# Dispatching tokens to expert slots by a scatter, with the residual kept in the output for adding scatters

## The chip, the cores and the metric

The kernel runs on one core of a Trainium2 chip, one launch, fp32 inputs and outputs in DRAM. The metric is the device time in microseconds of that core, the median of several runs. Engines are named as in the profile: PE is the matrix engine (PEld its weight loads), DVE the vector engine, ACT the scalar engine, POOL the GpSimd engine, SP the sync engine, which here only issues transfers.

## The reference, cut to what matters

The input is two batches of 2048 tokens of width 128, 4096 tokens in all. A first half (layer norm, linear attention, MLP) gives the residual stream `x`, called x1 below. What the change touches is the second half:

```
h   = layernorm(x) * (1 + cb) + sb
logits = h @ Wg; probs = softmax(logits)            # 8 experts
top_idx = top 512 tokens of each expert             # capacity
tok2exp = the best expert among those that took the token (or the argmax)
out_e  = gate[:, None] * (gelu(h @ W1[e]) @ W2[e])  # W1 128x256, W2 256x128
x = x + gb * sum_e out_e                            # gate is prob for tok2exp, else 0
```

Each token belongs to exactly one expert, so the rows can be sorted by expert and each expert multiplied with its own rows only.

## The kernel before, in words

Tokens are held in 32 tiles of 128 (token 16p+t of a batch is in partition p). The attention half runs in 8 groups of 4 tiles until about 118 us; a search for the thresholds of the experts runs on DVE, ACT and PE until about 151 us. POOL forms h, called h2, by token in `rows2[:, 1]` meanwhile (L380, L381). The last 4 tiles (one group, "dense") are not sorted: PE computes all 8 experts on them (`d_up` L843, `d_down` L853, ACT L574 and L578), and DVE picks (L1437). The other 28 tiles, 3584 tokens, are sorted by expert into 3584 slots of 28 tiles.

The steps of the sorted part, with their lines:

- DVE gets each token's slot, `posi` (L1340), then builds one-hot tiles (L1358 to L1361). PE multiplies them (L917), which inverts the map; DVE sums the result to `gidx`, the token of each slot (L1369, semaphore `slots_done`). DVE works out the expert of each of 35 items (`eid`, L1382), one-hots for the weights (L1386, L1388), and ten gate rows (L1395). Then it waits for PE's weight matmuls (`p_weights`, L961, 28 of them) and copies their result (L1401 to L1403).
- SP stores x1 and h2 of each group side by side into a table in DRAM, 1 KB per token (L240 to L245), then loads the experts' W1, 128 KB an item, in a ring of four (L251). At item 14 SP first waits for the dense result and stores it to the output (L255).
- POOL waits for the stores and `slots_done` and issues 28 indirect gathers (L406), one for each tile of slots: 128 rows of 1 KB from the table. Each has a semaphore of its own.
- For each tile PE waits for its gather and transposes the h2 half (L932), ACT copies it back (L620). Then come 35 items, one per pair of expert and tile that meet: PE up (L943), ACT gelu (L624), PE down (L952), DVE scales (L1417) and adds the result to the x1 half of the gathered rows (L1425). PE works as up(i+1), transpose(i+3), down(i). Between items DVE does a gate row (L1395) and, for items 1 to 11, the dense group's steps (L1431 to L1446). PE's first down waits for two small memsets of DVE (L1449, semaphore `y_free`).
- POOL, after its gathers, issues 28 indirect scatters of 512 byte rows to the output (L409). Scatter t waits until min(t + 8, 35) items are summed, as then tile t is complete whatever the split. SP waits for all of them at the end (L258).

The order of each engine's work is written out by hand; each engine runs its list in order, held by semaphores.

Of the kernel before, what the change touches and what calls it, by code (L numbers as in the profile page):

```python
# [8 lines left out]
ALU = mybir.AluOpType  # L9
# [3 lines left out]
P = 128  # L13
# [4 lines left out]
TB = L // P  # L18
# [22 lines left out]
SOFT = (((0, slice(0, TB)), (1, slice(0, TB - 2 * GT))), ((1, slice(TB - 2 * GT, TB)),))  # L41
SOFT_TILES = ((0, NT - 2 * GT), (NT - 2 * GT, NT))
LOW = 1 << HALF
BIG = 8193
# [3 lines left out]
def build(nc, x, Wq, Wm, W1, W2, g1, b1, g2, b2, Wg, EW1, EW2, c, wmod, table, out):  # L48
    with ExitStack() as ctx:
# [98 lines left out]
        def bf16_pairs(words, *dims):  # L148
# [10 lines left out]
        ecmp = take("feat", NI * E).rearrange("p (j e) -> p j e", e=E)  # L159
        row = rows2[:, :, :, :].rearrange("p a t d -> p (a t d)").rearrange("p (k c) -> p k c", c=2 * D)  # L160
        xt = x_sb
# [18 lines left out]
            lmax exp2 probs prt_ready counts totals keys low_ready klo_ready over_ready sover_ready thr_bits thr_ready rsum_ready base_ready  # L180
            tab_done h2t_done acounts
            rank_ready rbase_ready slot_ready hi_ready inv_ready ohw_ready slots_done items_done
# [4 lines left out]
        w_loaded = [sem(f"w_loaded{k}") for k in range(RW)]  # L187
        gathered = [sem(f"gathered{k}") for k in range(R)]
        scattered = sem("scattered")

        block = ctx.enter_context(nc.Block())

        def experts_of(engine, i):
            _, values = nc.values_load_multi_w_load_instructions(eid[0:1, i:min(i + RQ, NI)], engines=[engine])
            return [nc.s_assert_within(v, max(0, k - NP + 1), min(k, E - 1),
                                       skip_runtime_bounds_check_because="a piece's expert is counted from the experts' ends on the chip and"
                                                                         " lies between these for any input")
                    for k, v in enumerate(values, i)]

        def y2_bank(g):  # L200
# [18 lines left out]
        @block.sync  # L219
        def _(sp):  # L220
            xv = x.rearrange("b (p t) d -> b p t d", p=P)
            tv = table.rearrange("(b p t) c -> b p t c", b=B, p=P)
            sp.dma_start(bgroup(x_sb, 0), xv[0, :, 0:GT, :]).then_inc(ld_x[0], 16)
            sp.dma_start(wmod_sb[:, :], wmod).then_inc(S["ld_mod"], 16)
            weights = [(wm[:, :], Wm), (w1[:, :], W1), (w2[:, :, :], W2.rearrange("(k p) d -> p k d", p=P))]
            weights += [(rows[:, k, :], r.partition_broadcast(P)) for k, r in enumerate((g1, b1, g2, b2))]
            for g in range(1, G):
                t0 = g % GB * GT
                sp.dma_start(bgroup(x_sb, g), xv[g // GB, :, t0:t0 + GT, :]).then_inc(ld_x[g], 16)
                if g == 1:  # L230
                    sp.dma_start(wq[:, :], Wq).then_inc(S["ld_wq"], 16)
                for dst, src in weights[2 * (g - 3):2 * (g - 2)] if g >= 3 else ():
                    sp.dma_start(dst, src).then_inc(S["ld_attn"], 16)
            for k in range(2):
                sp.dma_start(ew[:, :, k * D:(k + 1) * D], EW2.rearrange("e (k p) d -> k p e d", p=P)[k]).then_inc(S["ld_moe"], 16)
            sp.dma_start(w1d[:, :, :], EW1.rearrange("e d f -> d e f")).then_inc(S["ld_w1d"], 16)
            for g in range(G):
                t0 = g % GB * GT
                sp.wait_ge(S["x1_done"], g + 1)
                sp.dma_start(tv[g // GB, :, t0:t0 + GT, D:2 * D], bgroup(x_sb, g)).then_inc(S["tab_done"], 16)  # L240
                if g < DG:
                    sp.wait_ge(S["h2t_done"], g + 1)
                    sp.dma_start(tv[g // GB, :, t0:t0 + GT, 0:D], bgroup(h2, g)).then_inc(S["tab_done"], 16)
                else:
                    sp.dma_start(tv[g // GB, :, t0:t0 + GT, 0:D], bgroup(x_sb, g)).then_inc(S["tab_done"], 16)  # L245
            sp.wait_ge(S["items_done"], 1)
            for i in range(NI):
                e = sp.value_load(eid[0:1, i:i + 1], min_val=0, max_val=E - 1)
                if i >= RW:
                    sp.wait_ge(S["up_ready"], i - RW + 1)  # L250
                sp.dma_start(wcur[:, i % RW:i % RW + 1, :], EW1[bass.ds(e, 1), :, :].rearrange("e d f -> d e f"))\  # L251
                  .then_inc(w_loaded[i % RW], 16)
                if i == NP // 2:
                    sp.wait_ge(S["out_d"], 1)
                    sp.dma_start(out.rearrange("b (p t) d -> b p t d", p=P)[B - 1, :, TB - GT:TB, :], bgroup(x_sb, DG))\  # L255
                      .then_inc(S["stored_d"], 16)
            sp.wait_ge(S["stored_d"], 16)
            sp.wait_ge(scattered, 16 * NP)  # L258
# [3 lines left out]
        def _(gp):  # L262
# [138 lines left out]

            gp.wait_ge(S["tab_done"], 16 * 2 * G)
            gp.wait_ge(S["slots_done"], 1)

            def gather(t):
                gp.indirect_dma_start(row[:, t, :], None, table[:, :], bass.IndirectOffsetOnAxis(gidx[:, t:t + 1], 0)).then_inc(gathered[t], 16)  # L406

            def scatter(t):
                gp.indirect_dma_start(out.rearrange("b l d -> (b l) d"), bass.IndirectOffsetOnAxis(gidx[:, t:t + 1], 0),  # L409
                                      row[:, t, D:2 * D], None).then_inc(scattered, 16)  # L410

            for t in range(NP):
                gather(t)
            for t in range(NP):
# [223 lines left out]
        def _(te):  # L638
# [291 lines left out]
            def p_xt(t):  # L930
                te.wait_ge(gathered[t], 16)
                te.transpose((pT, pF)[t % 2][:, 0:P], row[:, t, 0:D], ident[:, :]).then_inc(S["xt_ready"], 1)  # L932

# [24 lines left out]
            def p_weights(h):  # L958
# [4 lines left out]
                mm.then_inc(S["inv_ready"], 1)  # L963

            p_xt(0)
            p_weights(0)
            e_now = p_up(0)
            p_xt(1)
            p_xt(2)
            p_weights(1)  # L970
            for i in range(NI):
# [8 lines left out]
        def _(dve):  # L980
# [347 lines left out]
            for b in range(B):  # L1328
# [10 lines left out]
            link(dve.tensor_tensor(flat_e(place), flat_e(place), flat_e(oh), ALU.mult))  # L1339
            link(dve.tensor_reduce(posi[:, :].rearrange("p (b t) -> p b t", b=B), place[:, :, :, :].rearrange("p e b t -> p b t e"),  # L1340
                                   AX.X, ALU.add))
            dve.tensor_scalar(loi[:, :], posi[:, :], P - 1, None, ALU.bitwise_and)
# [61 lines left out]
            dve.wait_ge(S["slots_done"], 1)  # L1404


# [14 lines left out]
            def add_row(i, k):  # L1421
                dve.wait_ge(S["y_free"], i + 3)
                if i:
                    dve.wait_ge(S["sum_done"], i)
                dve.tensor_tensor(row[:, bass.ds(k, 1), D:2 * D], row[:, bass.ds(k, 1), D:2 * D], yw[:, i % 4:i % 4 + 1, :], ALU.add)\  # L1425
                   .then_inc(S["sum_done"], 1)
# [58 lines left out]
```

## Time and profile before

| | us |
|---|---|
| median of 3 runs | 277.49 (276.37 to 279.21) |
| the profiled execution, its own time | 277.27 |
| its span, from first to last instruction | 275.5 |
| PE busy | 191.9 (70%), mean granted clock 0.83 |
| DVE busy | 178.7 (65%) |
| POOL busy | 129.4 (47%) |
| ACT busy | 123.6 (45%) |

The span begins with the first instruction. The profiled execution's own time is 1.77 us more than its span, and 0.22 us under the median. Times of a timeline or a chain are microseconds from the span's start. The end of a PE row is modelled; what waits for it shows when it was really over.

### The profile page before, as it was taken

How to read it: one execution, taken by the hardware profiler on the slowest of the kernel's cores; microseconds unless marked ns; L12 is line 12 of the kernel's file. 1: busy time of each engine (PE TensorE's matmuls, PEld its weight loads, DVE VectorE, ACT ScalarE, POOL GpSimd, SP SyncE). 2: the span in 40 equal slices, each digit the busy share in tenths (PEclk: the TensorE clock that was granted, in tenths of full speed). 3: DMA queues.
4: the chain of work that ended last, by engine and by line, in shares of the span. 5: the costliest groups of instructions: out<-in, count | busy, mean ns of one | idle time of the engine just before them, and what ended most of it. 6: DMA issues, size and time to landing. Idle time of an engine off the chain costs nothing.

```text
span 275.5 us, 4426 instructions
## 1 busy us (share of the span) xinstructions
PE 191.9 (70%) x1151; PEld 150.6 (55%) x1151; DVE 178.7 (65%) x668; ACT 123.6 (45%) x394; POOL 129.4 (47%) x207
## 2 busy tenths in 40 slices
PE   0978989796799786797666989460204994878730
PEld 0546769576578665663443666450105974868620
DVE  2889979999977667988898789500001994433340
ACT  2178964474779786448768334010001341332210
POOL 7757203143455447307980003777750036555552
PEclk9999999999979999555757799955555899897985
DMA  6790000001000000002664000543330324433310
GB/s 206 210 322 27 2 1 2 0 0 39 2 0 1 2 1 0 0 0 79 190 193 114 0 2 19 174 116 115 114 95 26 90 88 146 125 115 115 118 38 29
DMA packets 22009, 20.09 MB, mean 73 GB/s; under 512 B 2464, under 2 KB 19360, under 8 KB 21984
## 3 DMA queue, kind: packets, MB, share of 16 engines
q1 hardware_dynamic: 19328, 14.29, 17.8%
q0 software_dynamic: 2240, 5.51, 6.5%
q8 instruction: 10, 0.16, 0.3%
q14 instruction: 15, 0.12, 0.2%
q10 hardware_dynamic: 416, 0.01, 0.1%
HBM read 13.51 MB, written 6.29 MB: 72 GB/s over the span
## 4 chain that ended last, share of the span: by engine, by line
DVE 39%; PE 26%; another core or an unknown queue 12%; POOL 7%; issue 6%; ACT 3%; DMA 2%; DVEq 1%; POOLq 1%; SPq 0%
DVE x_sb L1136 6%; DVE scr L1277 6%; PE pQ L952 5%; PE pH L943 5%; DVE bn L991 3%; POOL yr L278 3%; DVE t L1088 2%; POOL rs L278 2%; PE pQ L658 2%; POOL out_dram L409 2%; DVE x_sb L1089 2%; DVE rows L999 2%; DVE scr L1395 1%; DMA x_sb<-in_L_attn_x_dram 1%
## 5 line engine op out<-in xcount | busy, mean ns | idle before, releaser
L409 POOL DMA_INDIRECT out_dram<-rows,gidx x28 | 28.2, 1008 | 37.7 <-DVE rows L1425 31.9
L406 POOL DMA_INDIRECT rows<-table_dram,gidx x28 | 27.2, 973 | 33.2 <-DVE gidx L1369 24.9
L952 PE MATMUL pQ<-ew,u 128*128 (+1 forms) x140 | 25.9, 314 | 22.0 <-DVE dig L1449 15.8
L624 ACT ACTIVATE u<-pH 128x256 f32<-128x256 f32 x35 | 13.3, 385 | 52.3 <-PE pH L943 35.4
L943 PE MATMUL pH<-x_sb,hid 128*128 (+1 forms) x140 | 26.6, 321 | 12.7 <-issue 9.1
L952 PEld LDWEIGHTS pQ<-ew,u 128*128 128x128 f32 x140 | 21.5, 219 | 25.2 <-ACT u L624 16.5
L943 PEld LDWEIGHTS pH<-x_sb,hid 128*128 128x128 f32 x140 | 22.1, 225 | 14.2 <-issue 13.9
L1417 DVE SCALAR_TENSOR_TENSOR t<-pQ,wslot,scr 128x128 f32<-128x128 f32 x35 | 12.3, 351 | 26.2 <-PE pQ L952 24.7
L1401 DVE COPY inv<-pL 128x105 f32<-128x105 f32 x1 | 0.3, 270 | 32.9 <-remote 32.9
L356 POOL TENSOR_TENSOR scr<-feat,z 128x512 f32<-128x512 f32 x8 | 9.6, 1201 | 23.0 <-DVE z L1115 23.0
L511 ACT ACTIVATE sqj<-pQ 128x128 bf16<-128x128 f32 x60 | 15.7, 277 | 4.9 <-PE pQ L759 2.4
L528 ACT ACTIVATE rows<-x_sb,nm,rs 128x128 f32<-128x128 f32 x30 | 12.4, 483 | 11.0 <-DVE nm L1129 10.7
L278 POOL TENSOR_TENSOR rs<-ve,neghalf 128x4 f32<-128x4 f32 (+1 forms) x17 | 16.6, 977 | 1.4
L277 POOL TENSOR_SCALAR ve<-mv 128x4 f32<-128x4 f32 (+1 forms) x17 | 3.4, 202 | 28.9 <-DVE mv L994 26.4
L991 DVE BATCH_NORM_STATS2 bn<-x_sb 128x6 f32<-128x128 f32 x60 | 13.0, 279 | 5.0 <-DMA x_sb<-in_L_attn_x_dram 4.8
L1136 DVE SCALAR_TENSOR_TENSOR x_sb<-scr,yr,x_sb 128x128 f32<-128x128 f32 x28 | 11.1, 455 | 7.4 <-POOL yr L278 7.4
L765 PE MATMUL pH<-qT,mall 128*128 128x512 f32 x32 | 15.8, 617 | 0.0
L776 PEld LDWEIGHTS pQ<-w,hid 128*128 128x128 f32 x112 | 13.6, 192 | 3.4 <-issue 3.4
L759 PE MATMUL pQ<-mall,qT 128*128 128x128 f32 x64 | 9.8, 301 | 7.9 <-DVE scr L1119 7.9
L278 POOL TENSOR_TENSOR yr<-yv,neghalf 128x8 f32<-128x8 f32 x8 | 13.5, 1692 | 0.7
L759 PEld LDWEIGHTS pQ<-mall,qT 128*128 128x128 f32 x64 | 8.6, 208 | 9.4 <-issue 6.4
L776 PE MATMUL pQ<-w,hid 128*128 128x128 f32 x112 | 13.6, 275 | 0.0
(316 smaller groups left out, 535.5 us busy)
## 6 DMA issues: line engine op xcount, KB each, us to landing
hid<-in_L_ffn_W_dram SPq DMA_DIRECT2D x35, 128.0 KB
table_dram<-x_sb SPq DMA_DIRECT2D x9, 256.0 KB, 2.9
x_sb<-in_L_attn_x_dram SPq DMA_DIRECT2D x8, 256.0 KB, 5.0
table_dram<-rows SPq DMA_DIRECT2D x7, 256.0 KB, 2.3
ew<-in_L_ffn_W_dram SPq DMA_DIRECT2D x2, 512.0 KB, 9.4
w1d<-in_L_ffn_W_dram SPq DMA_DIRECT2D x1, 1024.0 KB, 10.5
rows<-table_dram,gidx POOLq DMA_INDIRECT x28
out_dram<-rows,gidx POOLq DMA_INDIRECT x28
```

What stands on the lines that cost most here:

```text
L278: return gp.tensor_tensor(dst, tmp, neghalf[:, 0:width], ALU.pow)
L406: gp.indirect_dma_start(row[:, t, :], None, table[:, :], bass.IndirectOffsetOnAxis(gidx[:, t:t + 1], 0)).then_inc(gathered[t], 16)
L409: gp.indirect_dma_start(out.rearrange("b l d -> (b l) d"), bass.IndirectOffsetOnAxis(gidx[:, t:t + 1], 0), row[:, t, D:2 * D], None).then_ ...
L511: last = act.activation(sqj[:, g % 2, k * GT + t, :], (y2_bank(g) if k else pQ0)[:, t * D:(t + 1) * D], ACT.Square, accum_out=ssq[:, g % R ...
L759: mm = te.matmul(pQ0[:, t * D:(t + 1) * D], qT[:, g % 2, t * P:(t + 1) * P], mall[:, b, 0:D], start=True, stop=True)
L765: mm = te.matmul(pH[f][:, :], mall[:, b, D + f * P:D + (f + 1) * P], qT[:, g % 2, :], start=True, stop=True)
L776: mm = te.matmul(y2_bank(g)[:, t * D:(t + 1) * D], hid[:, g % 2, f, t * P:(t + 1) * P], w2[:, f, :], start=(f == 0), stop=(f == 1))
L943: mm = te.matmul(pH[i % 2][:, f * P:(f + 1) * P], wcur[:, i % RW, f * P:(f + 1) * P], xt[:, bass.ds(i - e, 1), :], start=True, stop=True)
L952: mm = te.matmul(pQ[i % 2][:, 0:D], eh[:, i % 2, f * P:(f + 1) * P], ew[:, bass.ds(e, 1), f * D:(f + 1) * D], start=(f == 0), stop=(f == 1))
L991: last = dve.bn_stats(bn[:, g, t, :], x_sb[:, g * GT + t, :])
L1136: last = dve.scalar_tensor_tensor(x1, u[:, t, :], yr[:, g % RY, n + t:n + t + 1], x1, ALU.mult, ALU.add)
L1277: last = dve.tensor_scalar(junk[:, j, :], keys, cur[:, k, j:j + 1], None, ALU.is_lt, ALU.add, accum_out=cnt[:, j:j + 1])
```

## The change

The slots are used the other way round, and the residual takes another road.

- SP stores x1 alone, straight to the output, for the seven sorted groups; h2 is not stored, and the dense group is stored only when finished, as before.
- POOL waits for `posi` (a new semaphore on L1340), not for `gidx`, and issues 28 indirect scatters ("dispatch"): tile t of h2, by token, 512 byte rows, from SBUF to the slots in DRAM. They share one semaphore, `dispatched`.
- SP, after the first four weight loads, waits for all 28 dispatches and issues seven plain loads of four tiles of slots each (256 KB) to `row`. PE's transpose t waits for load t // 4.
- DVE, after its copies of the weights, waits for all dispatches too, clears `yacc` (28 tiles, 3584 fp32 a partition, where h2 stood) and adds items into it. PE's `p_weights` run ahead of the first transpose.
- The final scatters send `yacc` and add it to what the output holds (`compute_op=ALU.add`).

```diff
-            for g in range(G):
+            for g in range(DG):
                 sp.wait_ge(S["x1_done"], g + 1)
-                sp.dma_start(tv[g // GB, :, t0:t0 + GT, D:2 * D], bgroup(x_sb, g)).then_inc(S["tab_done"], 16)
-                if g < DG:
-                    sp.wait_ge(S["h2t_done"], g + 1)
-                    sp.dma_start(tv[g // GB, :, t0:t0 + GT, 0:D], bgroup(h2, g)).then_inc(S["tab_done"], 16)
-                else:
-                    sp.dma_start(tv[g // GB, :, t0:t0 + GT, 0:D], bgroup(x_sb, g)).then_inc(S["tab_done"], 16)
+                sp.dma_start(ov[g // GB, :, t0:t0 + GT, :], bgroup(x_sb, g)).then_inc(S["out_set"], 16)
             sp.wait_ge(S["items_done"], 1)
             for i in range(NI):
                 e = sp.value_load(eid[0:1, i:i + 1], min_val=0, max_val=E - 1)
+                if i == RW:
+                    sp.wait_ge(dispatched, 16 * NP)
+                    for k in range(NP // CHUNK):
+                        sp.dma_start(row[:, k * CHUNK:(k + 1) * CHUNK, :], slots[k * CHUNK * P:(k + 1) * CHUNK * P, :]
+                                     .rearrange("(k p) d -> p k d", p=P)).then_inc(loaded[k], 16)
...
-            gp.wait_ge(S["tab_done"], 16 * 2 * G)
-            gp.wait_ge(S["slots_done"], 1)
+            gp.wait_ge(S["h2t_done"], DG)
+            gp.wait_ge(S["out_set"], 16 * DG)
+            gp.wait_ge(S["posi_ready"], 1)
...
-            def gather(t):
-                gp.indirect_dma_start(row[:, t, :], None, table[:, :], bass.IndirectOffsetOnAxis(gidx[:, t:t + 1], 0)).then_inc(gathered[t], 16)
+            def dispatch(t):
+                gp.indirect_dma_start(slots, bass.IndirectOffsetOnAxis(posi[:, t:t + 1], 0), h2[:, t, :], None).then_inc(dispatched, 16)
...
             def scatter(t):
                 gp.indirect_dma_start(out.rearrange("b l d -> (b l) d"), bass.IndirectOffsetOnAxis(gidx[:, t:t + 1], 0),
-                                      row[:, t, D:2 * D], None).then_inc(scattered, 16)
+                                      yacc[:, t, :], None, compute_op=ALU.add).then_inc(scattered, 16)
             for t in range(NP):
-                gather(t)
+                dispatch(t)
+            gp.wait_ge(S["slots_done"], 1)
...
             def p_xt(t):
-                te.wait_ge(gathered[t], 16)
-                te.transpose((pT, pF)[t % 2][:, 0:P], row[:, t, 0:D], ident[:, :]).then_inc(S["xt_ready"], 1)
+                te.wait_ge(loaded[t // CHUNK], 16)
+                te.transpose((pT, pF)[t % 2][:, 0:P], row[:, t, :], ident[:, :]).then_inc(S["xt_ready"], 1)
...
+            p_weights(0)
+            p_weights(1)
             p_xt(0)
-            p_weights(0)
             e_now = p_up(0)
             p_xt(1)
             p_xt(2)
-            p_weights(1)
...
             dve.wait_ge(S["slots_done"], 1)
+            dve.wait_ge(dispatched, 16 * NP)
+            link(dve.memset(yacc[:, :, :], 0.0))
...
-                dve.tensor_tensor(row[:, bass.ds(k, 1), D:2 * D], row[:, bass.ds(k, 1), D:2 * D], yw[:, i % 4:i % 4 + 1, :], ALU.add)\
+                dve.tensor_tensor(yacc[:, bass.ds(k, 1), :], yacc[:, bass.ds(k, 1), :], yw[:, i % 4:i % 4 + 1, :], ALU.add)\
                    .then_inc(S["sum_done"], 1)
```

## Rows read from the trace of the kernel before

**Rows 1.** The page's part 4, shares of the chain that ended last, by engine

```profile
DVE 39%; PE 26%; another core or an unknown queue 12%; POOL 7%; issue 6%; ACT 3%; DMA 2%; DVEq 1%; POOLq 1%; SPq 0%
```

**Rows 2.** The chain in order of time (start, duration, what), 150 to 276 us

```profile
161.58 0.61 DVE posi L1340
...
168.24 0.12 DVE gidx L1369
...
173.46 2.72 DVE scr L1395 x10
176.18 32.92 another core or an unknown queue
209.12 0.28 DVE inv L1401
```

**Rows 3.** Timeline of POOL's indirect transfers: start, duration, what, idle before

```profile
169.25 1.47 POOL L406 DMA_INDIRECT rows<-table_dram,gidx  x1 [24.95 <-DVE gidx L1369]
171.03 0.97 POOL L406 DMA_INDIRECT rows<-table_dram,gidx  x1 [0.30 <-issue]
...
203.78 0.95 POOL L406 DMA_INDIRECT rows<-table_dram,gidx  x1 [0.30 <-issue]
224.35 1.48 POOL L409 DMA_INDIRECT out_dram<-rows,gidx  x1 [19.62 <-DVE rows L1425]
226.13 1.44 POOL L409 DMA_INDIRECT out_dram<-rows,gidx  x1 [0.30 <-issue]
...
268.41 0.97 POOL L409 DMA_INDIRECT out_dram<-rows,gidx  x1 [0.30 <-issue]
269.68 0.97 POOL L409 DMA_INDIRECT out_dram<-rows,gidx  x1 [0.30 <-issue]
```

**Rows 4.** Timeline of all engines, 176 to 212 us

```profile
180.48 1.44 PE L961 MATMUL pL<-featT 128*128 128x105 bf16 x14
...
181.72 1.18 PE L943 MATMUL pH<-x_sb,hid 128*128 128x128 f32 x4
...
182.90 0.42 PE L932 MATMUL pT<-ident,rows 128*128 128x128 f32 x1
...
183.12 1.45 PE L961 MATMUL pL<-featT 128*128 128x105 bf16 x14
...
192.28 0.27 ACT L620 COPY x_sb<-pF 128x128 f32<-128x128 f32 x1 [11.24 <-remote]
...
209.12 0.27 DVE L1401 COPY inv<-pL 128x105 f32<-128x105 f32 x1 [32.94 <-remote]
209.18 0.39 ACT L624 ACTIVATE u<-pH 128x256 f32<-128x256 f32 x1 [13.83 <-remote]
...
210.12 1.20 PE L952 MATMUL pQ<-ew,u 128*128 128x128 f32 x4 [15.78 <-DVE dig L1449]
```

**Rows 5.** Busy time in stretches (PE, PEld, DVE, ACT, POOL, clock, DMA share, GB/s)

```profile
163.00:176.00 13.00, 10.75 (x88) 7.93 (x86) 12.52 (x50) 4.15 (x7) 5.47 (x5) 1.00 0.24 71
176.00:204.80 28.80, 5.90 (x42) 5.03 (x40) 0.18 (x1) 1.67 (x5) 21.78 (x23) 0.54 0.39 115
210.10:224.30 14.20, 14.06 (x91) 13.23 (x92) 10.78 (x35) 5.17 (x20) 0.00 (x0) 0.79 0.31 88
224.30:270.70 46.40, 30.81 (x206) 27.39 (x206) 19.18 (x69) 11.01 (x39) 28.23 (x28) 0.89 0.34 104
```

**Rows 6.** Timeline of PE, ACT and POOL in one round of the scatters, 242 to 257 us

```profile
243.09 0.97 POOL L409 DMA_INDIRECT out_dram<-rows,gidx  x1 [1.86 <-DVE rows L1425]
...
245.58 0.71 PE L943 MATMUL pH<-x_sb,hid 128*128 x4
...
246.91 0.97 POOL L409 DMA_INDIRECT out_dram<-rows,gidx  x1 [0.30 <-issue]
...
248.89 0.38 ACT L624 ACTIVATE u<-pH 128x256 f32<-128x256 f32 x1 [0.98 <-remote]
...
249.85 0.97 POOL L409 DMA_INDIRECT out_dram<-rows,gidx  x1 [1.97 <-DVE rows L1425]
```

**Rows 7.** DMA issues of SP on the page: count, KB each, us to landing

```profile
table_dram<-x_sb SPq DMA_DIRECT2D x9, 256.0 KB, 2.9
```

**Rows 8.** DVE groups by form, 205 to 276 us: count, busy us, mean ns

```profile
L1446 DVE TENSOR_TENSOR x_sb<-x_sb,u 128x512 f32<-128x512 f32 x1 | 0.7, 696 | 0.0
L1425 DVE TENSOR_TENSOR rows<-rows,t 128x128 f32<-128x128 f32 x2 | 0.6, 286 | 0.1
L1434 DVE COPY u<-feat 128x512 f32<-128x512 f32 x1 | 0.4, 416 | 0.0
```

**Rows 9.** Timeline of PE, its last dense matmuls

```profile
174.12 2.02 PE L853 MATMUL pQ<-ew,qT 128*128 128x128 f32 x16 [0.77 <-issue]
```

**Rows 10.** The page's part 2, GB/s moved in 40 slices of the span

```profile
GB/s 206 210 322 27 2 1 2 0 0 39 2 0 1 2 1 0 0 0 79 190 193 114 0 2 19 174 116 115 114 95 26 90 88 146 125 115 115 118 38 29
```

More of the change, by code:

```diff
@@ L42 @@
 SOFT_TILES = ((0, NT - 2 * GT), (NT - 2 * GT, NT))
+CHUNK = 4
 LOW = 1 << HALF
@@ L159, in build @@
         ecmp = take("feat", NI * E).rearrange("p (j e) -> p j e", e=E)
-        row = rows2[:, :, :, :].rearrange("p a t d -> p (a t d)").rearrange("p (k c) -> p k c", c=2 * D)
+        row = rows2[:, 0, 0:NP, :]
+        yacc = rows2[:, 1, 0:NP, :]
         xt = x_sb
@@ L180, in build @@
             lmax exp2 probs prt_ready counts totals keys low_ready klo_ready over_ready sover_ready thr_bits thr_ready rsum_ready base_ready
-            tab_done h2t_done acounts
+            out_set h2t_done posi_ready acounts
             rank_ready rbase_ready slot_ready hi_ready inv_ready ohw_ready slots_done items_done
@@ L187, in build @@
         w_loaded = [sem(f"w_loaded{k}") for k in range(RW)]
-        gathered = [sem(f"gathered{k}") for k in range(R)]
-        scattered = sem("scattered")
+        loaded = [sem(f"loaded{k}") for k in range(NP // CHUNK)]
+        dispatched, scattered = sem("dispatched"), sem("scattered")
         block = ctx.enter_context(nc.Block())
@@ L198, in experts_of @@
                     for k, v in enumerate(values, i)]
+        slots = table.rearrange("l (a d) -> (l a) d", a=2)
         def y2_bank(g):
@@ L221, in _ @@
             xv = x.rearrange("b (p t) d -> b p t d", p=P)
-            tv = table.rearrange("(b p t) c -> b p t c", b=B, p=P)
+            ov = out.rearrange("b (p t) d -> b p t d", p=P)
             sp.dma_start(bgroup(x_sb, 0), xv[0, :, 0:GT, :]).then_inc(ld_x[0], 16)
@@ L254, in _ @@
                     sp.wait_ge(S["out_d"], 1)
-                    sp.dma_start(out.rearrange("b (p t) d -> b p t d", p=P)[B - 1, :, TB - GT:TB, :], bgroup(x_sb, DG))\
+                    sp.dma_start(ov[B - 1, :, TB - GT:TB, :], bgroup(x_sb, DG))\
                       .then_inc(S["stored_d"], 16)
@@ L1339, in _ @@
             link(dve.tensor_tensor(flat_e(place), flat_e(place), flat_e(oh), ALU.mult))
-            link(dve.tensor_reduce(posi[:, :].rearrange("p (b t) -> p b t", b=B), place[:, :, :, :].rearrange("p e b t -> p b t e"),
-                                   AX.X, ALU.add))
+            dve.tensor_reduce(posi[:, :].rearrange("p (b t) -> p b t", b=B), place[:, :, :, :].rearrange("p e b t -> p b t e"),
+                              AX.X, ALU.add).then_inc(S["posi_ready"], 1)
+            dve.wait_ge(S["posi_ready"], 1)
             dve.tensor_scalar(loi[:, :], posi[:, :], P - 1, None, ALU.bitwise_and)
```

## The prediction

> **What bounds the kernel now.** I read the page's chain first, then the chain in order of time, the timelines of POOL and of all engines, and last the busy time by stretch. The chain is led by DVE and PE, but 12% of it stands against nothing that the profile can name [rows 1]. In order of time that share is one piece: at 176.18 DVE has done its ten gate rows and starts its next instruction, the copy of the weight matmuls, at 209.12 [rows 2]. By PE's rows those matmuls were issued by 184.57 (183.12 + 1.45), and ACT too starts late on PE results that stand there as done, after 11.24 and 13.83 us [rows 4]. All this lies beside POOL's 28 gathers, from 169.25 to 204.73 (203.78 + 0.95), one each 1.25 us [rows 3]. So while POOL issues indirect transfers back to back, with DVE out of work, results of PE reach the others late, here until 4.4 us after POOL's last end (209.12 - 204.73). The first down of the item loop starts at 210.12 [rows 4]. From there the loop has two stretches [rows 5]: 14.2 us until POOL's first scatter at 224.35, in which PE (14.06) and DVE (10.78) are full, then 46.3 us until the last scatter has been issued (269.68 + 0.97 = 270.65) [rows 3]. In the second, 28 scatters at 1.27 us would take 35.7 (36.4 with the two slow first ones), the rest is a mutual wait: four scatters run, PE's results come late (the up of 245.58 reaches ACT at 248.89, one us after POOL's burst), PE catches up, and the next scatters come 6.76 us after the first four (249.85 - 243.09) [rows 6]. After POOL's last end come 4.85 us (275.5 - 270.65) of landing and closing.
>
> So the end is set by a chain: when POOL may start on indirect transfers, 28 of them, the loop's start, 14.2 us, 28 scatters, the tail.
>
> **The change part by part.**
>
> *Start of the first 28.* Gathers start 0.89 us after the sum that gives `gidx` ends (169.25 less 168.24 + 0.12). Dispatches wait for `posi`, done at 162.19 [rows 2]; the same lag gives 163.1. This is 6.2 us earlier. h2 and the stores ended some 15 us before and are covered.
>
> *The 28 dispatches.* They are not in the trace; nearest are the scatters, also 512 byte rows from SBUF to DRAM: first two 1.78 and 1.75 us apart, the others 1.27 where nothing is waited for (269.68 - 268.41), last 0.97: 1.78 + 1.75 + 25 x 1.275 + 0.97 = 36.4 us (gathers: 35.5) [rows 3]. Last end at 199.5. The last transfer must land; I take 1.5 us, an estimate between 1 and 2.9 (a plain 256 KB store took 2.9 [rows 7]): all dispatched at 201.0.
>
> *New serial steps.* Before, tile 0 was ready while later gathers ran; now all 28 must land, then SP's first load goes out and lands. A plain 256 KB transfer lands in 2.9 us [rows 7]; with 0.3 for SP: 204.2. The other six loads at 0.8 us each, 262 KB at the 322 GB/s of the third slice [rows 10], stay ahead of PE, which wants four tiles in over 4 us. Transpose, copy, up of item 0, up of item 1, gelu, at the slow clock that PE has after idleness: some 3.3 us from durations (transpose 0.42, copy 0.27, ups 1.18 each, gelu 0.39, partly side by side) [rows 4]. Down of item 0 could start at 207.5.
>
> *The memset on DVE.* 3584 fp32 elements. No row shows it. Above: at L1446 against L1425, 384 elements more cost 410 ns, 1.07 ns each, 3.9 us in all. Below: the 512-element copy at 0.42 times seven, 2.9 us less overheads, say 2.3 [rows 8]. I take 3.9, as the operation with no second read stream is unproven at double rate. It stands after the wait for the dispatches and after the copy of the weights. If PE's results come free 4.4 us after POOL's last end as before, DVE has them at 203.9, three small copies bring 204.6, memset until 208.5, first down 208.6. If they come free after 1 us, as in the scatter bursts [rows 6], the memset starts at 201.1, ends at 205.0, and loads decide: 207.5. Between both, the loop starts 1.5 to 2.6 us earlier than 210.12. Without the memset it would be 2.6 for either. POOL's queue waits for the sums behind it, nothing else.
>
> *PE's order and SP's.* The weight matmuls come ahead of the first transpose, 2.9 us (1.44 + 1.45) [rows 4], in the dead time. SP's fifth weight load is now behind seven loads, about 5.7 us of transfer from 201.3 [rows 10] and one of its own, so it lands near 210, and its item is the fifth, after 212: hidden. Losing the h2 stores (seven of 256 KB, before 146 us) frees nothing that anyone waits for.
>
> *The loop.* Same instructions; DVE adds into another tile. 14.2 us until the first scatter, 46.3 for the 28.
>
> *The adding scatters.* No row has one. Below: as the plain ones, 0.97 + 0.30, as the rows and the packet sizes of the payload are the same. Above: twice the issue time, if each row needs a read of the output as well as one of SBUF: 1.94 + 0.30 = 2.24 us. I take the lower, and 0.5 us more for the last landing, since the row nearest to it is the same instruction without the add; the upper is my first rival. The Trainium skill speaks for the upper: "Collectives: The Full Stack", section "The bandwidth ceiling: the fold count and why AG ≠ RS ≠ AR", says that the DMA's add is paid not in arithmetic but in a second source read, with two read descriptors per chunk. No run here shows it so far; by it the sum goes to that rival.
>
> *Sum.* Against the profiled execution (277.27, span 275.5): loop start -1.5 to -2.6, take -2.2; landing +0.5; -1.7, so 275.57; with the median 0.22 above it I say **275.8**. A measurement of this kernel tells about 1% from no change, 2.8 us; so this is inside it.
>
> The Trainium skill, "SBUF — State Buffer", section "Who interferes with whom", would have PE on ports of its own and never waiting for a DMA or POOL. The rows disagree as far as they go: 32.94 us pass before DVE's copy [rows 4]. By the rule, PE's results would be there in time and the start would be 207.5, the sum 275.4, within the forecast.
>
> **The rivals.**
>
> 1. *Adding scatters are dear: slower.* Place: POOL's second 28 issues. With s us from one issue to the next, the 28 take 28 s instead of 35.7, and the mutual wait (46.3 - 36.4 = 9.9 us) stays or shrinks as POOL leads alone. At 2.24: 62.7 + 0 to 10, from about 222, ends 285 to 295, plus 4.9 and 1.8: 291 to 301. At 1.6 (a third dearer): 44.8 + 9.9 gives 54.7, 8.4 more: 284. It decides from about s = 1.42, where it eats 4.2 us. For it: the output must be read, and PE's lateness lasts as long as POOL's bursts. Against: the same count of rows; gather and scatter differ in kind and cost 0.95 and 0.97. Its centre is 286.
>
> 2. *PE's backlog: slower.* The dispatches start 6.2 us earlier in PE's order. In 163 to 176 PE still has 88 matmuls to do (10.75 us busy) [rows 5], its last dense ones until 176.1 [rows 9]. Before, gathers and PE ran side by side from 169.25 to 176 without harm, with DVE busy. If instead PE slows from the dispatches' first microseconds, the inversion, three dense downs and the weights' matmuls are pushed past 199.5. In 176 to 204.8 it got through 42 [rows 5], so with 88 + 28 to do some 60 would be left, about 6 to 9 us with ACT's steps between: first down near 212, result 279 to 283, centre 281.
>
> 3. *The second stretch shifts in our favour.* Row traffic into SBUF halves (1 KB to 512 bytes) and the loop's rhythm with POOL could fall better, or PE's results aren't held by scatters: up to 4 us less than the sum, 271 to 272.
>
> 4. *No gain at all: the early start is lost* (dispatches take 1.35 us each, landing late): loop start as before, 277 to 278. It differs from the forecast by less than can be told; it goes with it.
>
> **How the numbers follow.** Forecast (with rival 4) 0.45; rival 1 0.33; rival 2 0.14; rival 3 0.08. The forecast's own range is 273 to 279. For all: 3 gives the low end, 272.5; the upper end 288 takes in rival 2 and the better part of rival 1, and leaves out its dear half. Under 274.7 (faster by over 1%): a third of the forecast's weight and rival 3, 0.24. Over 280.3: rival 1 almost whole, two thirds of rival 2, 0.03 of the forecast, 0.43. Between: 0.33.
>
> **What would show it.** POOL's first dispatch at 163 (right) and its last end at 199.5; the first slot load lands at 204; DVE's memset 3.9 us (2.3 would be the copy's rate); first down at 207.5 to 208.6; first adding scatter at 222 to 223, with 0.97 us each; rounds of four scatters in 6.8 us as before. Adding scatters over 1.1 us each are rival 1. PE's dense matmuls or L1369 well after 168.2 are rival 2. The forecast is wrong if the loop starts after 210, or if the stretch of scatters is not near 46 us.

## The result, and the profile after

The changed kernel takes 287.18 us (median of 10 runs, 286.18 to 289.07) against 276.96 for the kernel before (10 runs, 274.81 to 279.21): ratio 1.0383, 95% interval 1.0343 to 1.0424. It is slower by 10.2 us. Forecast was 275.8, 11.4 us less, and close to no change. The measured time lies in the range of 272.5 to 288, near its upper end. What happened is what rivals 1 and 2 describe, both at once.

The profiled execution took 287.46 us with a span of 285.7. First the page's part 4, shares of the chain that ended last, for [rows 1]:

```profile
DVE 34%; PE 23%; issue 14%; POOL 14%; another core or an unknown queue 5%; ACT 3%; DMA 3%; DVEq 1%; POOLq 1%; SPq 0%
```

POOL's share has doubled (7% to 14%), and "issue" has grown from 6% to 14%. The page's part 5 says what POOL does (count, busy us, mean ns, idle before):

```profile
L414 POOL DMA_INDIRECT out_dram<-rows,gidx x28 | 43.7, 1560 | 38.3 <-DVE rows L1433 31.9
L411 POOL DMA_INDIRECT table_dram<-rows,posi x28 | 27.3, 974 | 26.4 <-DVE posi L1346 18.2
```

In POOL's timeline (start, duration, what, idle before) these stand where those of [rows 3] stood:

```profile
163.40 1.22 POOL L411 DMA_INDIRECT table_dram<-rows,posi  x1 [18.20 <-DVE posi L1346]
...
197.94 0.95 POOL L411 DMA_INDIRECT table_dram<-rows,posi  x1 [0.30 <-issue]
228.70 1.59 POOL L414 DMA_INDIRECT out_dram<-rows,gidx  x1 [29.81 <-DVE rows L1433]
...
243.83 1.55 POOL L414 DMA_INDIRECT out_dram<-rows,gidx  x1 [0.30 <-issue]
245.69 1.55 POOL L414 DMA_INDIRECT out_dram<-rows,gidx  x1 [0.31 <-issue]
...
279.30 1.55 POOL L414 DMA_INDIRECT out_dram<-rows,gidx  x1 [0.30 <-issue]
```

The dispatches begin at 163.4 and are issued by 198.9, 5.8 us before the gathers were. An adding scatter holds POOL for 1.56 us where a plain one mostly took 0.97, and one follows the other every 1.86 us. The busy times by stretch, columns as in [rows 5] (the second line is a part of the first):

```profile
163.40:198.90 35.50, 10.80 (x71) 7.50 (x70) 12.71 (x50) 3.56 (x6) 27.27 (x28) 0.69 0.19 65
177.00:198.90 21.90, 3.75 (x16) 3.49 (x16) 0.00 (x0) 1.78 (x3) 16.71 (x18) 0.50 0.18 63
198.90:214.70 15.80, 7.17 (x56) 6.30 (x57) 3.77 (x6) 2.69 (x8) 0.00 (x0) 0.72 0.48 138
214.70:228.70 14.00, 13.64 (x94) 12.40 (x94) 11.18 (x36) 5.40 (x20) 0.00 (x0) 0.88 0.30 86
228.70:280.90 52.20, 27.91 (x202) 25.82 (x202) 18.37 (x68) 11.01 (x37) 43.69 (x28) 0.79 0.57 90
```

So the 10.2 us of span have two places. The loop starts at 214.7 instead of 210.1 (+4.6): the last dispatch ends 5.8 us earlier than the last gather did, but then 15.8 us pass until the first down, where before 5.4 did (210.12 - 204.73). And the 28 scatters take 52.15 us instead of 46.3 (+5.85). The first stretch of the loop (14.0 against 14.2) and the tail (4.85) are as before.

Why 15.8 us? ACT's timeline shows it:

```profile
167.25 0.60 ACT L580 ACTIVATE ex<-pQ 128x512 f32<-128x512 f32 x1 [0.73 <-issue]
187.54 0.59 ACT L584 COPY yd<-pQ 128x512 f32<-128x512 f32 x1 [19.69 <-issue]
192.43 0.60 ACT L580 ACTIVATE qT<-pF 128x512 f32<-128x512 f32 x1 [4.30 <-remote]
197.33 0.60 ACT L580 ACTIVATE qT<-pH 128x512 f32<-128x512 f32 x1 [4.30 <-remote]
203.05 0.59 ACT L584 COPY yd<-pQ 128x512 f32<-128x512 f32 x1 [5.13 <-remote]
207.57 0.59 ACT L584 COPY yd<-pQ 128x512 f32<-128x512 f32 x1 [3.93 <-PE pQ L859]
```

The last three dense `yd` copies come at 187.5, 203.1 and 207.6; in the kernel before they came at 169.9, 173.4 and 179.6:

```profile
170.75 0.60 ACT L574 ACTIVATE qT<-pF 128x512 f32<-128x512 f32 x1 [0.28 <-PE pF L843]
171.61 0.60 ACT L574 ACTIVATE qT<-pH 128x512 f32<-128x512 f32 x1 [0.26 <-PE pH L843]
173.39 0.59 ACT L578 COPY yd<-pQ 128x512 f32<-128x512 f32 x1 [1.19 <-issue]
179.55 0.59 ACT L578 COPY yd<-pQ 128x512 f32<-128x512 f32 x1 [5.57 <-remote]
```

The dense down whose copy is at 187.54 stands in PE's rows at 168.27, 2.03 us long, so its result was handed over 17 us after its modelled end. The result before it was in time (167.25). From about 5 us into POOL's burst PE crawls: in the 21.9 us from 177 to 198.9 its rows have one dense down, 16 matmuls, and nothing else. The granted clock is not the reason, as it was 1.00 until 177. That PE itself is late, and not only its signals to ACT, is suggested by what follows the burst: the copy at 203.05 comes 4.15 us after POOL's last end (198.90), about the 3.75 us that a dense down takes at the granted clock of 0.50. What is behind these downs in PE's order, the weight matmuls and the transposes, waits too (PE's and DVE's timelines):

```profile
168.27 2.03 PE L859 MATMUL pQ<-ew,qT 128*128 128x128 f32 x16
...
203.78 3.75 PE L859 MATMUL pQ<-ew,qT 128*128 128x128 f32 x16 [11.76 <-ACT yd L584]
208.26 1.57 PE L967 MATMUL pL<-featT 128*128 128x105 bf16 x28 [0.72 <-issue]
209.87 0.27 DVE L1408 COPY inv<-pL 128x105 f32<-128x105 f32 x1 [33.27 <-PE pL L967]
211.41 3.04 DVE L1413 MEMSET rows<- 128x3584 f32 x1 [0.81 <-DVE wslot L1410]
214.73 1.20 PE L958 MATMUL pQ<-ew,u 128*128 128x128 f32 x4 [2.00 <-DVE dig L1457]
```

DVE's copy of the weights waits 33.27 us, as it waited 32.94 before [rows 4]: the transfers moved by 5.8 us, this wait did not, since PE's backlog has filled what was gained. Behind the copy comes DVE's memset, and the first down waits for that (and for the tiny `dig` ones after it).

### The profile page after: what moved, and what is told of

Read it like the earlier page. It is cut to its first block, busy times and chain, and to the rows that moved or that the text cites. A ratio compares the mean times of both kernels' runs of the same rounds, so it can differ in the third digit from the quotient of the medians.

```text
span 285.7 us, 4426 instructions
## 1 busy us (share of the span) xinstructions
PE 188.1 (66%) x1151; PEld 146.7 (51%) x1151; DVE 181.5 (64%) x669; ACT 124.1 (43%) x394; POOL 144.8 (51%) x207
## 3 DMA queue, kind: packets, MB, share of 16 engines
q0 software_dynamic: 4928, 3.67, 8.9%
## 4 chain that ended last, share of the span: by engine, by line
DVE 34%; PE 23%; issue 14%; POOL 14%; another core or an unknown queue 5%; ACT 3%; DMA 3%; DVEq 1%; POOLq 1%; SPq 0%
POOL out_dram L414 8%; DVE x_sb L1142 6%; DVE scr L1283 5%; PE pQ L859 3%; DVE bn L997 3%; PE pH L949 3%; PE pQ L958 3%; POOL yr L282 2%; DVE t L1094 2%; POOL rs L282 2%; PE pQ L664 2%; DVE x_sb L1095 1%; DVE rows L1005 1%; DMA x_sb<-in_L_attn_x_dram 1%
## 5 line engine op out<-in xcount | busy, mean ns | idle before, releaser
L414 POOL DMA_INDIRECT out_dram<-rows,gidx x28 | 43.7, 1560 | 38.3 <-DVE rows L1433 31.9
L411 POOL DMA_INDIRECT table_dram<-rows,posi x28 | 27.3, 974 | 26.4 <-DVE posi L1346 18.2
L949 PE MATMUL pH<-x_sb,hid 128*128 (+1 forms) x140 | 24.7, 303 | 6.4 <-DMA hid<-in_L_ffn_W_dram 3.6
L958 PE MATMUL pQ<-ew,u 128*128 (+1 forms) x140 | 24.0, 298 | 2.5 <-DVE dig L1457 2.0
L949 PEld LDWEIGHTS pH<-x_sb,hid 128*128 128x128 f32 x140 | 20.4, 210 | 8.5 <-issue 7.9
L859 PE MATMUL pQ<-ew,ex 128*128 128x128 f32 x64 | 10.9, 336 | 16.2 <-issue 16.2
L859 PEld LDWEIGHTS pQ<-ew,ex 128*128 128x128 f32 x64 | 10.1, 244 | 17.5 <-issue 17.5
L859 PE MATMUL pQ<-ew,qT 128*128 128x128 f32 x64 | 11.0, 338 | 11.8 <-ACT yd L584 11.8
L771 PE MATMUL pH<-qT,mall 128*128 128x512 f32 x32 | 17.9, 690 | 0.0
L281 POOL TENSOR_SCALAR ve<-mv 128x4 f32<-128x4 f32 (+1 forms) x17 | 3.4, 202 | 28.2 <-DVE mv L1000 25.7
L534 ACT ACTIVATE rows<-x_sb,nm,rs 128x128 f32<-128x128 f32 x30 | 12.4, 482 | 12.3 <-DVE nm L1135 11.8
L859 PEld LDWEIGHTS pQ<-ew,qT 128*128 128x128 f32 x64 | 10.0, 243 | 12.8 <-issue 12.7
```

The source lines that it names most:

```text
L411: gp.indirect_dma_start(slots, bass.IndirectOffsetOnAxis(posi[:, t:t + 1], 0), h2[:, t, :], None).then_inc(dispatched, 16)
L771: mm = te.matmul(pH[f][:, :], mall[:, b, D + f * P:D + (f + 1) * P], qT[:, g % 2, :], start=True, stop=True)
L859: mm = te.matmul(pQ0[:, t * D:(t + 1) * D], ehd[e % 2][:, f, t * P:(t + 1) * P], ew[:, e, f * D:(f + 1) * D], start=(f == 0), stop=(f == 1 ...
L949: mm = te.matmul(pH[i % 2][:, f * P:(f + 1) * P], wcur[:, i % RW, f * P:(f + 1) * P], xt[:, bass.ds(i - e, 1), :], start=True, stop=True)
L958: mm = te.matmul(pQ[i % 2][:, 0:D], eh[:, i % 2, f * P:(f + 1) * P], ew[:, bass.ds(e, 1), f * D:(f + 1) * D], start=(f == 0), stop=(f == 1))
```

## The experiments

My theory after the result: two causes that add up. A, an adding scatter costs POOL 0.58 us more, which makes the stretch of scatters POOL's alone. B, transfers issued back to back hold PE (results of PE reach the other engines late), and starting them at 163 holds it while dense work is still owed. Rivals: the slots' loads or the serial steps set the loop's start; the traffic of the dispatches, not their issuing, slows PE. Each ratio compares with runs of the kernel before on the same chip, whose median lay between 277.04 and 277.66.

**The scatters without the add** (the residual is left out of the outputs):

```diff
-    yacc[:, t, :], None, compute_op=ALU.add).then_inc(scattered, 16)
+    yacc[:, t, :], None).then_inc(scattered, 16)
```

> The changed kernel with the last 28 scatters plain (no add): the output lacks the residual. Theory A (the add is dear on POOL, and a burst of plain scatters holds PE's results back): each scatter falls from 1.55 to 0.97 us, the loop still starts near 214.7, and the 28 take 46 us again instead of 52.2, with the mutual wait back; time 287.2 - 6 = about 281. Rival B (the add costs POOL time, but nothing holds PE): the 28 take 36 to 40 us, time 271 to 275. Rival C (the time went into landing, not issue): within 2 us of 287.

Measured: 281.48 us, ratio to before 1.0138 (1.0090 to 1.0185). The first down is at 215.74 and the 28 scatters take 45.66 us. The page's part 5:

```profile
L414 POOL DMA_INDIRECT out_dram<-rows,gidx x28 | 27.3, 976 | 48.0 <-DVE rows L1433 43.5 <-issue 4.6
```

The add is worth 5.7 us by the medians (287.18 - 281.48), 6.5 by the stretch of scatters (52.15 - 45.66); the loop of this execution started 1.0 us later. With the add gone POOL waits for DVE's sums again; what is left over before is the late loop start.

**The add alone in the kernel before** (`out` preset with the residual, which is counted twice):

```diff
+    sp.dma_start(out..., bgroup(x_sb, g)).then_inc(S["out_set"], 16)
...
-    row[:, t, D:2 * D], None).then_inc(scattered, 16)
+    row[:, t, D:2 * D], None, compute_op=ALU.add).then_inc(scattered, 16)
```

> The kernel before with one part of the change alone: its final scatters add to an output that SP has preset with the residual, so the residual counts twice. Theory A (the add costs 0.58 us more of POOL each and takes the mutual wait away): loop start unchanged near 210, scatters 1.56 us each, 52 us for the 28 in place of 46, time 277 + 5.8 = about 283. Rival B (the add's price in the changed kernel came from beside it, the slot tables or the cleared tile): scatters stay near 1 us, time 277.

Measured: 284.25 us, ratio 1.0243 (1.0213 to 1.0274). The loop starts at 210.84, the scatters take 52.98 us:

```profile
L413 POOL DMA_INDIRECT out_dram<-rows,gidx x28 | 44.1, 1576 | 28.1 <-DVE rows L1429 22.0 <-issue 6.1
```

By the medians the add costs 6.6 us here (284.25 - 277.66), by the stretch of scatters 6.7 (52.98 - 46.30): near the price from the other side. A is shown.

**The dispatches held back until `gidx` is summed** (`slots_done`), so that they wait for what the gathers waited for:

```diff
     gp.wait_ge(S["posi_ready"], 1)
+    gp.wait_ge(S["slots_done"], 1)
```

> The changed kernel, but POOL waits for gidx before its first dispatch, as the gathers did: start near 169.7 instead of 163.4. Theory A (the early start falls on the dense matmuls that PE still owes, and these crawl while POOL issues): all but the last dense down are out before PE is held, dispatches end at 205, first down of the loop at 211 to 213 in place of 214.7, time 284 to 286: starting later is no loss or even a gain. Rival B (the early start is a gain and only the new serial steps cost): everything moves by 6.2 us, first down near 221, time near 293.

Measured: 284.75 us, ratio 1.0260 (1.0212 to 1.0307). The dispatches start 7.7 us later, at 171.07, the first down only 0.7 us later, at 215.41 (I had expected 211 to 213), and the kernel is 2.4 us faster by the medians. The profiled execution is the slowest of the four (286.82); in it the late start is made up in the loop's first stretch, 12.4 us at a granted clock of 0.96 against 14.0 at 0.88. From its timelines:

```profile
171.71 0.59 ACT L584 COPY yd<-pQ 128x512 f32<-128x512 f32 x1 [2.41 <-PE pQ L859]
...
181.35 0.59 ACT L584 COPY yd<-pQ 128x512 f32<-128x512 f32 x1 [5.55 <-remote]
...
208.16 4.30 SPq L251 DMA_DIRECT2D rows<-table_dram  x7
209.04 3.04 DVE L1413 MEMSET rows<- 128x3584 f32 x1 [11.42 <-DMA table_dram<-rows,posi]
211.14 0.47 PE L938 MATMUL pT<-ident,rows 128*128 128x128 f32 x1 [26.59 <-DMA rows<-table_dram]
...
215.41 0.85 PE L958 MATMUL pQ<-ew,u 128*128 128x128 f32 x3
```

The last dense copy starts at 181.4, 1.8 us later than before. From the last dispatch (206.87) to the first down are 8.5 us: these are the serial steps alone, by way of the loads (DVE's memset is over at 212.08). In the changed kernel 15.8 stood there, so some 7 of them are backlog.

**Less dense work in the changed kernel** (most dense matmuls of experts 5 to 7 are left out, so their part of the outputs is missing):

```diff
-    te.matmul(up_bank(k)[:, :], w1d[...], h2T[:, DG % 2, :], ...
+    cols = slice(0, P if k >= 14 else W)
+    te.matmul(up_bank(k)[:, cols], w1d[...], h2T[:, DG % 2, cols], ...
...
+    if e >= 5:
+        ...
+        return
```

> The changed kernel with most of the dense matmuls that PE still owes at 168 us left out (experts 5 to 7 of the dense group get one of 16 down matmuls, expert 7 a quarter of its up columns). Theory A (PE's backlog is what holds the loop back): weight matmuls are done before the dispatches end, the loop starts at 208 to 211 with the slot loads or the memset as the last wait, time 281 to 284. Rival B (the serial road from dispatch to load to transpose, or the memset, holds it): first down stays at 214 to 215, time 287.

Measured: 280.41 us, ratio 1.0120 (1.0066 to 1.0174). All engines at the start of the loop:

```profile
198.69 4.80 SPq L251 DMA_DIRECT2D rows<-table_dram  x7
...
201.72 0.48 PE L944 MATMUL pT<-ident,rows 128*128 128x128 f32 x1 [22.09 <-DMA rows<-table_dram]
201.74 0.27 DVE L1414 COPY inv<-pL 128x105 f32<-128x105 f32 x1 [26.63 <-remote]
...
203.28 3.04 DVE L1419 MEMSET rows<- 128x3584 f32 x1 [0.81 <-DVE wslot L1416]
...
206.59 0.77 PE L964 MATMUL pQ<-ew,u 128*128 128x128 f32 x2 [0.39 <-DVE dig L1463]
```

First down at 206.59, 8.1 us earlier, and earlier than the 208 to 211 that I expected. From the first dispatch to the first down are 44.7 us (206.59 - 161.92), 51.3 in the changed kernel: the backlog is 6.6 us of it. Here the memset comes last: DVE gets the weights 4.3 us after POOL's last end (201.74 - 197.40), the down starts 9.2 us after it. In the changed kernel DVE got them after 11.0 us (209.87 - 198.90), and these 6.6 us more are the backlog again. The kernel still loses to before, since the scatters take 52.27 us.

Both prices taken off the 287.18, 5.7 us for the add and 6.6 for the backlog, leave 274.9 us. This is an estimate, no run has both; it lies near the forecast of 275.8, so the two causes are enough for the whole miss.

**Is it the bytes? Dispatches of 64-byte rows** (an eighth of the bytes; slots hold a part of each row):

```diff
-    gp.indirect_dma_start(slots, ..., h2[:, t, :], None)
+    gp.indirect_dma_start(thin, ..., h2[:, t, 0:16], None)
```

> The changed kernel with dispatches and slot loads of 16 of the 128 columns (64 bytes a row instead of 512), so the experts see incomplete rows. Same 28 instructions on POOL, an eighth of the bytes. Theory A (PE is held by POOL's issuing of indirect transfers): POOL stays at 0.96 us each, the fifth dense copy of ACT still comes near 187, first down near 214. Rival B (PE is held by the traffic of these transfers): the copies come in time, near 171 to 180, first down near 205 to 208.

One run: 287.83 us, first down at 215.34. ACT's `yd` copies come late all the same:

```profile
181.09 0.58 ACT L585 COPY yd<-pQ 128x512 f32<-128x512 f32 x1 [12.68 <-remote]
...
203.66 0.58 ACT L585 COPY yd<-pQ 128x512 f32<-128x512 f32 x1 [16.31 <-remote]
```

The bytes are out as the cause; the count of transfers, or of their rows, is not.

**Is it the direction? Gathers 5.4 us earlier in the kernel before** (they take `posi` as their rows, so other rows come to the slots; the scatters wait for `gidx` as before):

```diff
-    gp.wait_ge(S["slots_done"], 1)
+    gp.wait_ge(S["posi_ready"], 1)
...
+    gp.wait_ge(S["slots_done"], 1)
```

> The kernel before, but its gathers wait for posi only and use posi as the list of rows, so they fetch other rows than the reference's: the early start alone, with gathers in place of scatters. Theory A (any 28 indirect transfers issued from 163 hold back what PE still owes): the dense copies of ACT come at 187 and after, first down of the loop at 208 to 213 instead of 210.1, time 275 to 280. Rival B (only scatters hold PE, gathers don't): gathers end 6.3 us earlier, first down near 204, time near 271.

Measured: 276.99 us, ratio 1.0002 (0.9960 to 1.0044). The gathers run from 163.81 to 199.24, and the first down is at 212.16, 2 us later than before:

```profile
185.21 0.59 ACT L579 COPY yd<-pQ 128x512 f32<-128x512 f32 x1 [16.93 <-remote]
...
203.50 0.59 ACT L579 COPY yd<-pQ 128x512 f32<-128x512 f32 x1 [8.59 <-remote]
208.01 0.59 ACT L579 COPY yd<-pQ 128x512 f32<-128x512 f32 x1 [3.93 <-PE pQ L854]
```

Plain gathers hold PE as plain scatters do. The time is that of before all the same, as the loop's first stretch takes 12.6 us, not 14.2, at a granted clock of 1.00 against 0.80: PE has worked off its backlog just before. An early start of the 28 transfers buys nothing in either kernel.

**Is it every indirect transfer? All dispatches adding** (onto slots that hold other data, so other rows reach the experts):

```diff
-    gp.indirect_dma_start(slots, ..., h2[:, t, :], None)
+    gp.indirect_dma_start(slots, ..., h2[:, t, :], None, compute_op=ALU.add)
```

> The changed kernel with dispatches that add, onto slots that SP has filled before, so the experts see other rows. Theory A (an adding transfer leaves PE free, where a plain one holds it, as in the scatters at the end): dispatches take 1.56 us each, end at about 215, but ACT's dense copies come in time, by 180 us. Rival B (any back-to-back indirect transfers hold PE, and the scatters at the end did not because PE and DVE were in step): the copies come late, after 187 us.

One run: 298.32 us. The dispatches take from 163.94 to 216.70 (mean 1.59 us each), but ACT's copies are in time, with POOL in the middle of its burst:

```profile
170.76 0.58 ACT L586 COPY yd<-pQ 128x512 f32<-128x512 f32 x1 [2.40 <-PE pQ L861]
...
174.26 0.58 ACT L586 COPY yd<-pQ 128x512 f32<-128x512 f32 x1 [1.19 <-PE pQ L861]
177.05 0.58 ACT L586 COPY yd<-pQ 128x512 f32<-128x512 f32 x1 [2.20 <-issue]
```

In this run the adding transfers are dear for POOL and leave PE alone. In the changed kernel's second stretch POOL does not wait for DVE's sums between two scatters (38.3 - 29.81 leaves 8.5 us of idle time, 27 gaps of about 0.3): the mutual wait is missing.

**Both properties used: only the first 7 dispatches add** (onto slots preset to zeros), while PE still has dense work; the other 21 are plain:

```diff
+    sp.dma_start(slots[...]..., zero4[:, :, :]).then_inc(S["out_set"], 16)
...
+    ..., **(dict(compute_op=ALU.add) if t < 7 else {}))
```

> The changed kernel, slots preset to zeros, with the first 7 of the 28 dispatches adding and 21 plain; nothing is left out. Theory A (PE's backlog of some 7 us comes from being held by plain dispatches in 168 to 177): the dense copies come by 178, dispatches end 4 us later at 203.5, loop starts near 211 in place of 214.7; time near 284. Rival B (the loop's start is set by something else): start at 218, time near 291.

Measured: 284.69 us, ratio 1.0266 (1.0199 to 1.0334). The last dense copy comes at 177.14, the last dispatch ends at 204.36 (198.90 in the changed kernel) and the first down is at 212.86 (214.73). The backlog is gone: from the last dispatch to the first down are 8.5 us and not 15.8, as with the late dispatches. The dearer dispatches take 5.5 of these 7.3 us back, so the loop starts 1.9 us earlier, and the adding scatters (51.64 us) are untouched.

**The kernel before with a better use of its waits.** In [rows 5] DVE works for 10.78 of the loop's first 14.2 us, with the dense sums among its work, and for 19.18 of the 46.4 us of the scatters. The sums moved there:

```diff
-    if 1 <= i <= E + 3:
-        dense_step(i - 1)
+    if DLATE <= i <= DLATE + E + 2:
+        dense_step(i - DLATE)
```

(`DLATE` is 12, and SP's wait for `out_d` moves with them, from item 14 to item 26.)

> The kernel before with DVE's eleven dense steps moved from items 1 to 11 to items 12 to 22, and SP's wait for them from item 14 to item 26. Theory A (the stretch from first down to first scatter is paced by these steps, and the wait of SP costs PE 3.5 us at item 15): first scatter 3 us sooner, time 272 to 275. Rival B (the second stretch is paced by POOL and PE holding each other, and gives the gain back): 276 to 278.

Measured: 274.63 us, ratio 0.9886 (0.9841 to 0.9932). By stretch:

```profile
211.20:223.20 12.00, 11.95 (x87) 11.93 (x88) 7.11 (x26) 4.86 (x18) 0.00 (x0) 0.82 0.31 90
223.20:267.90 44.70, 29.34 (x211) 24.98 (x209) 22.86 (x77) 11.59 (x39) 28.22 (x28) 0.99 0.37 111
```

The first stretch takes 12.0 us in place of 14.2, DVE's work in it 7.11 in place of 10.78; the second takes 44.7 in place of 46.4. The loop's start is 1.1 later than in before, which takes part of it back, so the first scatter comes 1.1 us sooner and not the 3 that I expected. The granted clock of the second stretch was 0.99 in this execution against 0.89 before; how much of its 1.7 us is the clock's is not told apart. The kernel is faster than either of the two.

**Adding scatters in small doses.** If plain ones hold PE and adding ones don't, a mix could balance the two. On top of the last kernel, with `out` preset to zeros, every third scatter adds:

```diff
+    ..., **(dict(compute_op=ALU.add) if t % 3 == 1 else {}))
```

> e8's kernel with the output preset to zeros and every third of the 28 final scatters adding (the sum is the same). Theory A (PE is held by a run of plain transfers, and an adding one between them frees it): the 28 take 28 x 1.27 + 9 x 0.58 = 41 us with little mutual wait, against 44.6 in e8; time 3 us under e8, near 272. Rival B (two plain ones in a row are enough to hold PE): mutual wait stays, 48 to 50 us, time 278 or more.

Measured: 273.55 us, ratio 0.9821 (0.9741 to 0.9901). In the profiled execution, the slowest of the four (275.54), POOL's mean lies between the two kinds:

```profile
L417 POOL DMA_INDIRECT out_dram<-rows,gidx x28 | 34.1, 1218 | 28.9 <-DVE rows L1434 21.9 <-issue 7.0
```

The 28 take 45.5 us there (223.41 to 268.93), not the 41 that I expected, and 44.6 in the run without adding ones. POOL's idle time between them shrank from 16.4 to 11.4 us, but its busy time grew from 28.2 to 34.1.

And with the first 12 adding instead (`t < 12`):

> e8's kernel with the output preset to zeros and the first 12 final scatters adding, the last 16 plain. Theory A: PE runs free during 22 us of adding scatters, is held in the 20 us of plain ones with about half its items done; total 43 to 47 us, time 273 to 277. Rival B (all of the add's price is lost, nothing won): 44.6 + 7 = 51.6 us, time 281.

Measured: 275.73 us, ratio 0.9938 (0.9905 to 0.9972), in the 273 to 277 that I expected. The mix by thirds has the lowest median of all, but its interval overlaps that of the run without it; whether the mix gains anything is not settled. Both it and the deferred sums alone beat the kernel before.

## Why the prediction was right or wrong

**Start of the first 28, and the dispatches: right.** 163.40 against 163.1; last end 198.9 against 199.5.

**New serial steps and the memset: right.** Loads were to go out and land 3.2 us after the landed dispatches; in the run with few dense matmuls the first was issued at 198.69 and PE began on it at 201.72, 3.0 us. The memset's row is 3.04 us long, but 0.81 us of idleness stand before it, though its waits were long over; from the end of the `wslot` sum to the memset's end are 3.85 us (202.47 to 206.32), my 3.9. From the last dispatch to the first down I had 8.0 us where the loads decide and 9.1 where the memset does (207.5 or 208.6 less 199.5); measured without a backlog are 8.5 by the loads (late dispatches, 7 adding) and 9.2 by the memset (few dense, 206.59 - 197.40).

**PE's order: wrong, and the first step that failed.** I put the weight matmuls, 2.9 us, "in the dead time", which assumed that PE gets to them there. The term that failed with it is "If PE's results come free 4.4 us after POOL's last end as before": I took the lag of before for a constant, and it grows with the work that PE still owes. It measured 11.0 us (198.90 to 209.87), and 4.3 with few dense matmuls. I had written down the way in which PE would not get there, as rival 2, and gave it 0.14, on the ground that "gathers and PE ran side by side from 169.25 to 176 without harm". The trace of before had the counter-sign in the same seconds: its last dense copy ran at 179.55 after 5.57 us of idleness, though PE's rows end that down near 176 [rows 9]. It takes about 5 us of transfers until PE is held, so 7 us of overlap showed only the edge. The changed kernel has two more dense ups and two more downs beyond that edge, and pays 6.6 us. In this rival 2 was wrong in part: PE did not slow from the first microseconds, and the inversion was in time (`gidx` is summed at 168.60, against 168.24 before). Without the add the kernel takes 281.48, and rival 2 had its centre at 281.

**The adding scatters: wrong, and the second.** "I take the lower, and 0.5 us more for the last landing, since the row nearest to it is the same instruction without the add": 1.56 us was measured against 0.97, with the 0.30 between them 1.86 from one to the next. My bounds of 0.97 and 1.94 held it. In the terms of rival 1, s is 1.86, above the 1.42 from which it decides; 28 x 1.86 = 52.1 is the whole stretch (52.15), with a mutual wait of nothing out of the "0 to 10". The loop's last down starts at 261.85 and DVE's last sum ends at 263.1; POOL issues until 280.85, and in those last 17.7 us nothing else works. In the terms of the sum: 46.3 us for the 28 measured 52.15. The extra 0.5 us for the last landing was not needed; the tail is 4.85 us, as before.

The rule that I weighed, a second source read for each add (the Trainium skill, "Collectives: The Full Stack", section "The bandwidth ceiling: the fold count and why AG ≠ RS ≠ AR"), pointed the right way. The page states it for reads and not for POOL; I took from it that an issue would double, and it measured 1.6 times as long. That a second read is the reason is not shown here. I had the rule and a bound, and the row of an instruction that differs in just this was no reason to prefer the lower end.

**The loop's first stretch: right** (14.0 against 14.2). **The second: wrong in its cause too.** "Rounds of four scatters in 6.8 us as before" are gone, for the reason above.

**The forecast's structure.** I gave the two rivals as alternatives. They lie at different places of the chain and are independent, so they add: 4.6 and 5.85 us make the measured 10.2 to within 0.3. A case "both" would have stood at 286 to 288. It lies inside my range by luck: the upper end was set to take in most of rival 1 by itself.

## What to carry to other kernels

An early start of a burst of plain indirect transfers was worth nothing here while PE still owed work that others wait for: count PE's remaining work from the burst's start, not only POOL's. An indirect transfer that accumulates costs POOL 1.86 us per 128 rows here where a plain one costs 1.27. What it saved in this kernel is the x1 half of each gathered row, 512 bytes; DVE's adds are all still there. It pays only where POOL has the time. And before moving a burst, look for an engine that is loaded in one stretch and waits in the next: moving DVE's dense sums there gave 1.1%, a part of which may be the clock's.

## What the runs showed of the hardware

Plain indirect transfers, issued back to back, hold PE. In the changed kernel an up of two fp32 matmuls with 512 columns reaches ACT 4.9 us after the one before it (192.43 to 197.33), in before 0.86 (170.75 to 171.61). It happens with gathers of 1 KB rows and with scatters of 512 and of 64 byte rows. The profile doesn't name it: PE's rows keep their modelled ends, and the loss stands as idleness of ACT or DVE against "remote" or "issue". The Trainium skill ("SBUF — State Buffer", section "Who interferes with whom") states, of the ports to SBUF, that DMA never contends with a compute engine and that PE waits on nobody; the 19.69 us before ACT's copy say otherwise here, and the measurement decides. What holds PE, at a port or elsewhere, stays open. Adding transfers don't do it, at two thirds of the rate (1.86 us for 1.27); 28 of them (one run) and 7 of them showed this. Whether the rate or the kind of transfer is the reason was not tried.

The software queue's packets tell the two kinds apart (part 3 of the page, changed kernel, then the run without the add):

```profile
q0 software_dynamic: 4928, 3.67, 8.9%
```

```profile
q0 software_dynamic: 1792, 3.67, 3.7%
```

The bytes are equal. 56 plain transfers make 1792 packets, 32 each; so the 28 adding ones make 4928 - 896 = 4032, 144 each.
